# A two-layer gated cross-attention and mixture-of-experts kernel: rounding half of the second layer's up weights earlier, and moving the last waits of each stage to the first loads that need them

### What is the reference?

```python
x = x + tanh(g_xattn[0]) * L0_xattn(layernorm(x), ctx)      # 8 heads of 64, softmax over 361 context rows
x = x + tanh(g_ffn[0])   * L0_ffn(layernorm(x))             # 8 experts, top 2, silu(gate) * up, hidden 512
x = x + tanh(g_xattn[1]) * L1_xattn(ctx, layernorm(x), mask) # 4 heads of 64, keys from context and latents, rms-normed
x = x + tanh(g_ffn[1])   * L1_ffn(layernorm(x))             # 16 experts, top 4 of the 2 best groups of 4, hidden 256

# L1_ffn, x2 is 3200 x 256
for e in range(16):
    we = sum(weights * (indices == e), axis=-1)
    h = silu(x2 @ W1[e].T + b1[e]) * (x2 @ W3[e].T + b3[e])
    y = y + (h @ W2[e].T + b2[e]) * we[:, None]
```

### What was edited?

Second attention's tail: the rounded tile of the second experts' up weights is given a place over buffers of `attention1`. ScalarE makes all four quarters of it there, after its last work of the routing and ahead of its eight `empty_tails` transfers. VectorE subtracts quarters 0 and 1 behind the tile list; quarters 2 and 3 stay at the start of `experts1`. The waits for a stage's last transfers leave the stage's end. In their place GpSimd and SyncE of the next stage wait for them: SyncE ahead of its first loads (of slots, of x, of rows), GpSimd ahead of its first gather or scatter-add. The copies and subtractions have the same shapes and number as before.

```diff
--- before.py
+++ after.py
@@ -97,7 +97,7 @@
...
             tile_e=sb("tile_e", [1, P], I32), tile_r=sb("tile_r", [1, P], I32), tile_s=sb("tile_s", [1, P], I32),
-            kv0_loaded=sem("kv0_loaded"), w0_loaded=sem("w0_loaded"), w1_loaded=sem("w1_loaded"), filled=sem("filled"), order_known=sem("order_known"),
+            kv0_loaded=sem("kv0_loaded"), w0_loaded=sem("w0_loaded"), w1_loaded=sem("w1_loaded"), stored0=sem("stored0"), slots0_out=sem("slots0_out"), scattered0=[sem(f"scattered{q}_0") for q in range(2)], filled=sem("filled"), order_known=sem("order_known"),
         )
...
@@ -124,7 +124,9 @@
...
             sb, ps, sem = maker(second)
-            c.update(late=sb("late", [P, 3 * E1 * F1]), bias_in=sem("bias_in"), emptied=sem("emptied"))
+            c.update(late=sb("late", [P, 3 * E1 * F1]), bias_in=sem("bias_in"), stored1=sem("stored1"), rows_out=[sem(f"rows_out{k}") for k in range(2)], emptied=sem("emptied"))
+            c.update(w1_high=sem("w1_high"), w1_low=sem("w1_low"), w1_hi_at=-(-nc.sbuf_base // 32) * 32)
+            c["w1_hi"] = nc.alloc_sbuf_tensor_at("w13_hi1", [P, E1, 2 * F1], F32R, offset=c["w1_hi_at"])
             attention1(nc, maker, a, dram, c)
...
@@ -374,7 +376,7 @@
...
         x_in, c_in = sem("x_in0"), sem("c_in0")
-        stored, slots_out = sem("stored0"), sem("slots_out0")
+        stored, slots_out = c["stored0"], c["slots0_out"]
         ready, w_high, w_low = sem("ready0"), sem("w_high"), sem("w_low")
...
@@ -446,7 +448,6 @@
...
                 store(B - 1)
-                s.wait_ge(stored, 32 * B)
 
...
@@ -956,7 +957,6 @@
...
                     at(i + 1, normalise, 0)
-                g.wait_ge(slots_out, 32 * B)
 
...
@@ -997,6 +997,8 @@
...
         mb = sb("mb", [N, 2, K1])
+        assert nc.sbuf_base >= c["w1_hi_at"] + 4 * E1 * 2 * F1
+        w13_1 = expert_views(c, 1)[0]
         gmax, gtop, gidx = sb("gmax", [N, 8]), sb("gtop", [N, 8]), sb("gidx", [N, 8], U32)
...
@@ -1008,8 +1010,8 @@
...
         x_in, c_in = sem("x_in1"), sem("c_in1")
-        stored, plan, emptied = sem("stored1"), sem("plan1"), c["emptied"]
-        slots_out = [sem(f"slots_out{k}_1") for k in range(2)]
+        stored, plan, emptied = c["stored1"], sem("plan1"), c["emptied"]
+        slots_out = c["rows_out"]
         ready, padded = sem("ready1"), sem("padded")
...
@@ -1074,6 +1076,9 @@
...
                 for i in range(-4, B + 1):
+                    if i == -4:
+                        for q in range(2):
+                            s.wait_ge(c["scattered0"][q], 16 * len(range(q, NT0, 2)))
                     if i == -3:
...
@@ -1094,7 +1099,6 @@
...
                 empty_tails(s, range(0, E1 // 2))
-                s.wait_ge(stored, 16 * B)
 
...
@@ -1341,6 +1345,10 @@
...
                     at(i, p_transposed, 1)
+                s.wait_ge(x1_done, B)
+                s.wait_ge(c["experts1_loaded"], 16 * W1_LOADS)
+                for q in range(4):
+                    s.activation(c["w1_hi"][:, 4 * q:4 * q + 4, :], w13_1[:, 4 * q:4 * q + 4, 0, :], ACT.Copy).then_inc(c["w1_high"], 1)
                 s.wait_ge(plan, 1)
...
@@ -1548,6 +1556,10 @@
...
                 v.tensor_copy(c["tile_r"][:, :], psY[0:1, P:2 * P])
+                for q in range(2):
+                    v.wait_ge(c["w1_high"], q + 1)
+                    low_part = w13_1[:, 4 * q:4 * q + 4, 0, :]
+                    v.tensor_tensor(low_part.bitcast(F32R), low_part, c["w1_hi"][:, 4 * q:4 * q + 4, :].bitcast(F32), ALU.subtract).then_inc(c["w1_low"], 1)
 
...
@@ -1611,8 +1623,6 @@
...
                     at(i + 3, ctx_norm)
-                g.wait_ge(slots_out[0], 64 * (B // 2))
-                g.wait_ge(slots_out[1], 64 * (B // 2))
 
...
@@ -1649,7 +1659,7 @@
...
         gathered, bias_in = [sem(f"gathered{q}_{L}") for q in range(4)], None if L0 else sem("bias_in1")
-        scattered = [sem(f"scattered{q}_{L}") for q in range(2)]
+        scattered = c["scattered0"]
         x_mm, g_mm, u_mm, h_mm, d_mm = sem("x_mm" + L), sem("g_mm" + L), sem("u_mm" + L), sem("h_mm" + L), sem("d_mm" + L)
...
@@ -1682,6 +1692,7 @@
...
 
+                g.wait_ge(c["stored0"], 32 * B)
                 gather(0)
...
@@ -1691,8 +1702,6 @@
...
                 scatter(NT - 1)
-                g.wait_ge(scattered[0], 16 * ((NT + 1) // 2))
-                g.wait_ge(scattered[1], 16 * (NT // 2))
                 for q in range(4):
...
@@ -1763,6 +1772,7 @@
...
 
+                s.wait_ge(c["slots0_out"], 32 * B)
                 for j in range(4):
...
@@ -1909,7 +1919,8 @@
...
         psX, psG, psH, psD = ps("psX1", [P, 2, 512]), ps("psG1", [P, 2, 512]), ps("psH1", [P, 512]), ps("psD1", [P, 2, 512])
-        w_hi = sb("w13_hi1", [P, E, 2 * F], F32R)
+        w_hi = c["w1_hi"]
+        sb("w13_hi_place", [P, (c["w1_hi_at"] + 4 * E * 2 * F - nc.sbuf_base) // 4])
         xr = nc.alloc_sbuf_tensor_at("xr", [P, RING, ROW], F32, offset=c["dead_at"])
...
@@ -1925,7 +1936,7 @@
...
         x_high, x_low = sem("x_high1"), sem("x_low1")
-        w_high, w_low = sem("w_high1"), sem("w_low1")
+        w_low = c["w1_low"]
         pre_done, hid_done, yb_done, y_done = sem("pre_done1"), sem("hid_done1"), sem("yb_done1"), sem("y_done1")
...
@@ -1945,6 +1956,7 @@
...
 
+                g.wait_ge(c["stored1"], 16 * B)
                 for j in range(NT):
...
@@ -1981,8 +1993,7 @@
...
 
-                for q in range(4):
-                    v.wait_ge(w_high, q + 1)
+                for q in range(2, 4):
                     v.tensor_tensor(w13[:, 4 * q:4 * q + 4, 0, :].bitcast(F32R), w13[:, 4 * q:4 * q + 4, 0, :],
...
@@ -2008,6 +2019,8 @@
...
                 s.wait_ge(c["emptied"], 16 * E1)
+                for k in range(2):
+                    s.wait_ge(c["rows_out"][k], 64 * (B // 2))
                 for j in range(NT):
...
@@ -2035,9 +2048,6 @@
...
 
-                s.wait_ge(c["experts1_loaded"], 16 * W1_LOADS)
-                for q in range(4):
-                    s.activation(w_hi[:, 4 * q:4 * q + 4, :], w13[:, 4 * q:4 * q + 4, 0, :], ACT.Copy).then_inc(w_high, 1)
                 x_transposed(0)
...
                 for j in range(NT):

```

### What did one profiled run look like?

One profiled execution on the slowest core, in us unless ns is written; L12 is line 12 of the kernel. 1 busy time (PEld: TensorE's weight loads), 2 busy tenths in 40 slices (PEclk: granted clock), 3 DMA queues, 4 the chain that ended last, 5 costly groups with the idle time before them and its releaser, 6 DMA issues. The chain is left out here.

```text
span 2035.1 us, 41826 instructions
## 1 busy us (share of the span) xinstructions
PE 1879.1 (92%) x11917; PEld 1381.7 (68%) x11917; DVE 1363.5 (67%) x4364; ACT 1054.9 (52%) x2664; POOL 1080.2 (53%) x1246
## 2 busy tenths in 40 slices
PE   5999999999999389999969999999999848999997
PEld 4888888888887268888825555555555525777675
DVE  4788888888887533332237787878888646666665
ACT  2555545454554323323238877887878724444443
POOL 2444545444444344455445777777777633555555
PEclk9999999999999589999979999999999958999999
DMA  4121111111115223333311111121111954555654
GB/s 139 51 57 28 42 28 42 29 41 34 36 43 194 71 43 53 53 53 50 52 33 32 57 52 52 51 58 53 56 54 49 318 178 76 97 94 93 97 95 67
DMA packets 138416, 142.35 MB, mean 70 GB/s; under 512 B 31658, under 2 KB 128658, under 8 KB 137816
## 3 DMA queue, kind: packets, MB, share of 16 engines
q1 hardware_dynamic: 98586, 92.90, 15.4%
q0 software_dynamic: 37888, 44.51, 13.7%
q10 hardware_dynamic: 1726, 2.28, 0.4%
HBM read 89.88 MB, written 51.94 MB: 70 GB/s over the span
## 5 line engine op out<-in xcount | busy, mean ns | idle before, releaser
L1945 POOL DMA_INDIRECT out<-y,xr x115 | 178.6, 1553 | 184.1 <-DVE y L1982 112.5
L924 POOL TENSOR_SCALAR prob<-prob,rc 100x363 f32<-100x363 f32 x256 | 147.9, 588 | 177.4 <-DVE rc L738 174.4
L633 ACT ACTIVATE prob<-psS,nm 100x361 f32<-100x361 f32 x256 | 141.6, 562 | 79.2 <-DVE nm L733 79.2
L1145 PE MATMUL psJ<-wkv,cTn 96*121 96x512 f32 x384 | 177.7, 600 | 0.0
L1682 POOL DMA_INDIRECT acc<-y,slots x57 | 90.4, 1586 | 136.6 <-DVE y L1741 123.7
L1597 POOL DMA_INDIRECT rows<-row,pos_of x128 | 136.6, 1067 | 44.0 <-issue 34.5
L1718 DVE TENSOR_TENSOR hid<-psU,gate 128x512 f32<-128x512 f32 x57 | 39.5, 693 | 158.9 <-PE psU L1834 158.9
L1582 POOL TENSOR_TENSOR rk<-rk,neghalf 121x12 f32<-121x12 f32 x64 | 127.4, 1991 | 5.3
L733 DVE TENSOR_REDUCE nm<-psS 100x2 f32<-100x722 f32 x128 | 115.9, 906 | 17.4 <-PE psS L522 9.9
L1966 DVE TENSOR_TENSOR pre<-psG,late 128x512 f32<-128x512 f32 x115 | 79.6, 692 | 67.0 <-PE psG L2072 66.1
L2088 PE MATMUL psD<-expert_w,hT 128*128 x460 | 120.1, 383 | 1.2 <-ACT hT L2036 0.6
(11 more groups left out here) (329 smaller groups left out, 5579.1 us busy)
## 6 DMA issues: line engine op xcount, KB each, us to landing
xr<-rows SPq DMA_DIRECT2D x115, 136.5 KB
expert_w<-in_L_ffn_moe_w SPq DMA_DIRECT2D x8, 1024.0 KB
late<-in_ctx SPq DMA_DIRECT2D x32, 181.5 KB
cT<-in_ctxT SPq DMA_DIRECT2D x32, 180.5 KB
cT<-in_ctxT SPq DMA_DIRECT2D x64, 90.2 KB
expert_w<-in_L_ffn_moe_w SPq DMA_DIRECT2D x8, 512.0 KB
expert_w<-in_L_ffn_W1T SPq DMA_DIRECT2D x16, 256.0 KB
expert_w<-in_L_ffn_W3T SPq DMA_DIRECT2D x16, 256.0 KB
```

What stands on the lines that cost most here:

```text
L633: s.activation(prob[:, q, 0:S], psS[0:N, h, 0:S], ACT.Exp, bias=nm[:, q:q + 1], accum_out=rs[:, q:q + 1]).then_inc(exp_done, 1)
L924: g.tensor_scalar(prob[:, q, :], prob[:, q, :], rc[:, q:q + 1], 1.0, ALU.mult, ALU.mult).then_inc(prob_done, 1)
L1145: mm = t.matmul(ph[0:rows, 0:cols], lhs, wt[:, k, :], start=k == 0, stop=k == 1)
L1945: g.indirect_dma_start(acc, bass.IndirectOffsetOnAxis(row_token[:, j % RING, :], 0), y[:, j % 4, :], None, compute_op=ALU.add).then_inc(sc ...
```

### How long did it take before?

| | before |
|---|---|
| median of 3 runs | 2038.93 us |
| profiled execution | 2036.78 us |
| its span | 2035.1 us |
| PE busy | 1879.1 us (92%) |
| DVE busy | 1363.5 us (67%) |
| ACT busy | 1054.9 us (52%) |
| POOL busy | 1080.2 us (53%) |

### What was predicted before the run?

TensorE was taken to bound the kernel except for its waits at three stage boundaries. Gains of 6, 5 and 1.3 us summed to -12.3 us of 2038.9, so 2026.6 us, range 2021 to 2033.

### Faster or slower?

About level: a run takes 0.36% less time than it did.

| | before | after |
|---|---|---|
| median of 9 runs each | 2033.16 us | 2028.88 us |
| ratio, 95% interval | 1 | 0.9964 (0.9948 to 0.998) |
| profiled execution | 2036.78 us | 2024.50 us |
| its span | 2035.1 us | 2022.7 us |

The kernel is faster by 0.36%, which is 7.3 us of 2033 (0.0036 x 2033), with an interval from 4.1 to 10.6 us. The means of the nine runs differ by as much (2034.5 and 2027.2 us), the medians by 4.3 us: the nine runs after the change fall in two groups, four from 2023.3 to 2025.0 us and five from 2028.9 to 2030.4, and the median is the lowest of the upper five. The two profiled spans differ by 12.4 us; 3.9 us of that lie ahead of anything the change touches, so the spans can't be compared whole, and each boundary is measured from an instruction of its own just ahead of it.

A forecast was written before the change was run, and what follows sets the result against it.

The forecast's parts named there:

- two steps that both held: Second attention to last experts: two 2.2 us subtractions follow the meeting, ScalarE's 7.3 us copies fit its idle stretch; -6 us.
- The reading that SyncE's transfers alone set that meeting: Second attention to last experts: SyncE's empty-row transfers issue until 1673.58 us, ScalarE starts 1.2 us later, the meeting's cost.
- the first boundary: First attention to first experts: the scatter's landing holds the meeting; without that wait rounding starts 5.7 us sooner; -5 us taken.
- the gather would come last at the first boundary: First experts' start: the gather starts some 2 us sooner, takes 2.4 us, must land, and may come last; no separate chance.
- the way to no gain: Subtractions stretch scatters, late copies move the last meeting up to 7 us, first boundary gives 2 us: 2037 us; within 0.3%, 0.11.
- The second boundary: First experts to second attention: only the 1.2 us meeting is hidden, as the first load still awaits the landing; -1.3 us.

### Why was the prediction right in its direction, and which step was too large?

The change made the kernel faster by 0.36% (7.3 us, 4.1 to 10.6), the median 2028.88 us; 2026.6 us (2021 to 2033) was forecast, from a sum of -12.3 us on the median of 2038.9 us then known. Nine runs of the kernel before have their median at 2033.16 us, so the absolute figure came nearer than the difference did, by luck: the median known then lay 5.8 us above that of the nine, and too large a gain was taken off it.

**The main cause, by the traces, is the rounding that left the start of the last stage: ScalarE's four copies and two of VectorE's four subtractions.** From the last add of the second attention to the last stage's first product the kernel took 36.32 us before and 30.10 us after. With the rounding moved alone, and every wait put back, it took 30.56 us, with the waits moved alone 35.22 us. So the rounding is worth 5.8 us of the 6.2, the waits 1.1 us without it and 0.5 us with it. The timed runs don't rank the two parts: each alone gained about as much (3.1 us for the rounding, 3.3 for the waits, over all boundaries). The forecast was 6 us, from two steps that both held: behind the meeting (the point where all engines wait for each other between two stages) only two subtractions remain (4.49 us), done when the first rows arrive (1670.85 and 1670.99 us), and ScalarE's four copies (7.29 us) fit ahead of its transfers (end at 1654.95, transfers from 1655.28). The reading that SyncE's transfers alone set that meeting was off by a little: before the change the drain of GpSimd (each engine ends a stage with a DRAIN instruction) ended last, 0.5 us behind SyncE's.

**The step that failed is the first boundary, first attention to first experts, forecast at 5 us and worth 1.4.** From the last add of the attention to TensorE's first transpose of the experts the kernel took 37.96 us before and 36.58 us after. The prediction took the 7 us from GpSimd's last slot scatter (ended 699.46) to VectorE's next subtraction (706.42) for the scatter's landing, and expected 5.7 of them to go with the wait, 5 after a cut for the gather. The landing came 1.2 us after the scatter (700.64). The rest was GpSimd's drain at the block's end, 5.29 us from 700.83 to 706.12. With the wait gone the drain's record starts while the last two scatters are still under way (689.51), and ends at 700.85, 5.30 us after the last of them (695.55) where it had ended 6.66 us after it: only that 1.4 us is saved. The idle time ahead of VectorE's subtraction is put down to the line of the block's end, which doesn't say which engine came last or what it was doing; the timeline leaves the drains out, and the gap had been given wholly to the transfer. That VectorE's subtractions beside the scatter made the drain long is excluded: with those moved away the scatter took 0.99 us instead of 5.03, and the drain still ended 5.30 us after it. What the drain does in that time no run shows.

**The rivals.** That the gather would come last at the first boundary did not come about: TensorE stood idle for 22.80 us, and VectorE's subtractions ended it, not the gathered rows. The gather was to start some 2 us sooner and gained 0.5: it starts 29.25 us after the last add, against 29.77 before. Nor did the way to no gain, in which scatters stretched by subtractions and late copies on ScalarE push its transfers and hold the last meeting: ScalarE's transfers started 12.20 us after the last add before and after, and the last four row scatters took 0.99 us each and ended at 1659.99 us, before the two moved subtractions began at 1660.51. A slot scatter was stretched at the first boundary alone, by as much before (5.12 us) as after (5.03).

**The second boundary, first experts to second attention, was forecast at 1.3 us and gave 1.9.** Taking the meeting's 1.2 us to be all that overlaps with the scatter-adds' landing left out the drain, which overlaps with it too: it ended 2.45 us after the landing with the wait ahead of it, and 0.50 us after it without.

**The sum.** In the two traces the boundaries give 1.4 + 1.9 + 6.2 = 9.5 us; 12.3 was forecast, and 3.6 us of the first boundary are the difference, less what the others gave over. The timed 7.3 us is lower still, and both parts alone came out lower in time (3.1 and 3.3 us) than in their traces (5.8 and 4.5). One piece of that is seen: in the profiled execution after the change TensorE's granted clock stayed at its lower level (1.2 GHz) for longer once it had work again, 7.0 us after the first transpose of the first experts against 5.6 before, and 5.3 us after the first product of the last stage against 2.4. Those two stages were 0.7 and 1.2 us longer: 304.15 against 303.43 us from the first transpose to the issue of the last scatter-add, and 349.57 against 348.38 us from the first product to the end of the span. With either part alone the lower level lasted 4.8 us at the first of these places and 2.4 to 3.5 us at the second, and the two stages took 303.1 and 348.5 to 348.6 us. With the whole change but for the two subtractions in the first attention's tail it lasted 7.6 and 2.8 us, and the stages took 304.4 and 348.6 us. So it isn't tied to either part alone, and with one profile of each kernel it stays open whether it falls on the whole change more often than on the kernel before. The two profiled spans, 12.3 us apart before rounding, add up from 3.9 us ahead of the first boundary, 9.5 at the three boundaries and 0.8 within the second attention, less 1.9 in the two expert stages. What remains of the gap stays open too: the interval of the whole change (4.1 to 10.6) holds 9.5 us and that of the waits alone (0.8 to 5.7) holds 4.5, but the 5.8 us of the rounding alone lie just above theirs (0.6 to 5.7).

### What carries over to other kernels?

Work that must precede a stage's first product is worth moving into the tail ahead of the meeting, where the engine that does it is idle, and worth nearly its length as long as what then comes last is near. Here the wait behind the meeting shrank from 10.84 us of copies and subtractions (1674.75 to 1685.59) to 4.49 us, 6.4 us less, and the first product came 5.8 us sooner, as the first rows then set it. Moving a wait for transfers across a meeting was worth at these boundaries what it took off the last drain, and not the landing that the timeline seems to show: 1.4 and 1.9 us at the first two, and 0.5 to 1.1 us at the third, where the end of SyncE's transfers is close to that of the drain. Work that delays the meeting can still be worth doing ahead of it: with the two subtractions taken out of the first attention's tail the meeting came 3.9 us sooner, yet TensorE started 0.5 us later, as it then waited for seven subtractions behind the meeting instead of five. Before pricing a gap at a block's end, look for the drain of every engine there, above all of the one that issues indirect DMAs.

### What did the runs show of the hardware?

GpSimd's drain after indirect DMAs costs time of its own. Begun after the landing it took 5.29 us at the end of the first attention, 2.26 us after the first experts and 3.00 us after the second attention, the same to 0.01 us in the kernel before and in the one with the rounding alone. Begun ahead of the landing, in the three kernels without the waits, it ended 4.12, 0.50 and 1.51 us after the landing, again the same to 0.01 us. At the second and third boundaries its end goes with the landing and not with the scatter: counted from the end of the last scatter it ended 6.08, 5.22 and 5.61 us later at the third in these three kernels, counted from the landing 1.51 us in each. At the first boundary these runs can't tell the two apart, as the landing came 1.18 to 1.19 us after the scatter's end every time. What GpSimd does in its drain, and why it is longer at the first boundary, isn't known.

A VectorE subtraction from two tiles in SBUF holds up GpSimd's indirect DMA: the same slot scatter took 5.03 us beside two subtractions (4.47 us together) and 0.99 us without them. The Trainium skill says so on the page "SBUF — State Buffer", section "Who interferes with whom": a VectorE instruction with two SBUF inputs contends with a GpSimd instruction that reads SBUF, and contention on the ports that the two share is an exclusive lock. By that rule the scatter, issued 0.3 us after the two subtractions began, would be held up while they run, and the trace agrees: they ended at 694.68 us, the scatter at 695.55. A scatter that began first was held up too. In the kernel before, one that started 0.1 us ahead of a single subtraction took 3.30 us:

```profile
681.99 3.30 POOL L940 DMA_INDIRECT table<-slot,pos  x1 [0.27 <-issue]
682.09 2.29 DVE L330 TENSOR_TENSOR expert_w<-expert_w,w_hi 128x2048 fp32r<-128x2048 f32 x1
```

Executions of the same code in the first attention, which no kernel here changes up to its last add, fall into two groups: the add stands at 679.6 to 680.0 us in three profiles and at 675.6 to 675.7 in two. The granted clock between 650 and 662 us goes with it. The rows are of the view by stretches: length, busy time and instructions of PE, PEld, DVE, ACT and POOL, then the clock, the DMA share and GB/s; first of the kernel before, then of the one after:

```profile
650.00:662.00 12.00, 9.19 (x58) 7.33 (x58) 6.50 (x19) 3.10 (x12) 3.97 (x7) 0.57 0.00 0
```
```profile
650.00:662.00 12.00, 8.54 (x93) 6.87 (x95) 9.11 (x29) 4.39 (x16) 5.25 (x10) 1.00 0.04 10
```

At 0.57 the first execution ran most of these 12 us at the lower level (1.2 GHz) and did 58 matmuls in it, the second ran at 2.4 GHz and did 93. From 600 to 650 us TensorE was busy for 50.00 and 49.91 us at a clock of 1.00 in both. From 650.0 to 651.4 us it was nearly idle in both (busy for 0.23 and 0.17 us), and the granted clock fell behind that in the first alone; what decides it isn't shown. One VectorE instruction, the 80th ahead of the add, starts at 643.27 us in the first and at 642.95 in the second, the add itself at 679.62 and 675.72: 3.6 us between two executions of the same code, more than any single wait moved here. The nine timed runs after the change fall in two groups as well, some 5 us apart: four with a mean granted clock of 0.963 to 0.964, and five with 0.960 to 0.961. That the same fall of the clock parts them isn't shown.
